# When the late loads are issued, who sums the first layer's filters, and where the set-up for the later layers runs, in an eight-layer hybrid network

**Trace summary.** How to read it: one execution, slowest core, us unless ns; L and a number is a source line. 1 busy time by engine, 2 the same in 40 slices (tenths; PEclk the granted TensorE clock), 3 DMA queues, 4 the chain that set the end, 5 groups by cost and what they waited for, 6 DMA issues and landing times.

```text
span 903.7 us, 10586 instructions; the slowest of 8 cores (886.9 to 903.7 us)
## 1 busy us (share of the span) xinstructions
PE 771.3 (85%) x4141; PEld 397.8 (44%) x4141; DVE 432.3 (48%) x862; ACT 338.0 (37%) x511; POOL 105.7 (12%) x120
## 2 busy tenths in 40 slices
PE   5556688398997979988899797999999998789998
PEld 2445525134444335643444433664344454543443
DVE  3433214649844537635984453643433328934322
ACT  3446522024673034533467303543212246433121
POOL 2044800210000010001000001101000123100000
PEclk9555565579998989999999898996999968999999
DMA  7930000000000000000000002000000000000000
GB/s 163 294 105 1 2 1 0 0 1 1 0 1 1 0 1 1 1 1 0 1 1 1 0 1 93 1 1 1 0 0 1 0 1 1 1 1 1 0 1 12
DMA packets 9974, 15.65 MB, mean 17 GB/s; under 512 B 3970, under 2 KB 6788, under 8 KB 9412
## 3 DMA queue, kind: packets, MB, share of 16 engines
q1 hardware_dynamic: 9924, 14.97, 5.9%
HBM read 14.70 MB, written 0.26 MB: 17 GB/s over the span
## 4 chain that ended last, share of the span: by engine, by line
PE 67%; DVE 14%; issue 8%; ACT 5%; POOL 4%; POOLq 1%; DMA 0%; ACTq 0%; SPq 0%; DVEq 0%; PEldq 0%
PE banks L658 61%; DVE work L1614 5%; POOL delta L2527 3%; ACT L2070 2%; ACT work L2070 2%; PE banks L693 1%; ACT delta L2070 1%; PE banks L802 1%; POOL work L2477 1%; DVE hT L1492 1%; ACT sq L2070 1%; PE banks L762 1%; POOLq L621 1%; PE banks L808 1%; PE banks L1309 0%
## 5 line engine op out<-in xcount | busy, mean ns | idle before, releaser
L2070 ACT ACTIVATE work<-banks 128x512 f32<-128x512 f32 (+8 forms) x266 | 176.0, 679 | 281.1 <-PE banks L658 273.8
L658 PE MATMUL banks<-work,weights 128*128 128x512 f32 (+3 forms) x440 | 213.0, 612 | 7.4 <-DVE work L1824 2.3
L658 PEld LDWEIGHTS banks<-work,weights 128*128 128x128 f32 (+2 forms) x440 | 80.7, 193 | 105.7 <-issue 87.8
L1614 DVE TENSOR_REDUCE work<-banks 128x1 f32<-128x512 f32 (+3 forms) x192 | 113.2, 620 | 28.7 <-PE banks L658 27.5
L658 PE MATMUL banks<-km,qs 128*128 128x512 f32 (+5 forms) x224 | 95.1, 450 | 7.8 <-DVE work L1614 2.7
L658 PE MATMUL banks<-delta 32*32 32x32 f32 (+7 forms) x1072 | 67.4, 297 | 38.9 <-issue 10.8
L1882 DVE TENSOR_TENSOR work<-work,banks 128x512 f32<-128x512 f32 x64 | 44.0, 688 | 100.5 <-ACT work L2070 76.9
L658 PE MATMUL banks<-hT,weights 128*128 128x512 f32 x156 | 82.4, 639 | 1.9 <-ACT work L2070 1.2
L658 PEld LDWEIGHTS banks<-delta 32*32 32x32 f32 (+2 forms) x1072 | 46.1, 166 | 59.7 <-issue 26.8
L658 PE MATMUL banks<-qa,km 128*128 128x512 f32 (+5 forms) x256 | 72.0, 374 | 0.4
L658 PE MATMUL banks<-work 128*32 128x512 f32 (+8 forms) x778 | 66.8, 404 | 4.0 <-ACT work L2070 3.8
(11 more groups left out here) (268 smaller groups left out, 778.5 us busy)
## 6 DMA issues: line engine op xcount, KB each, us to landing
weights<-in_mo_gate SPq DMA_DIRECT2D x1, 2048.0 KB
weights<-in_mo_up SPq DMA_DIRECT2D x1, 2048.0 KB
weights<-in_mo_down SPq DMA_DIRECT2D x1, 2048.0 KB, 10.6
weights<-in_ff_w SPq DMA_DIRECT2D x1, 1024.0 KB
delta<-in_band_qk SPq DMA_DIRECT2D x1, 320.0 KB
delta<-in_band_kq SPq DMA_DIRECT2D x1, 320.0 KB
xT<-in_x SPq DMA_DIRECT2D x1, 256.0 KB, 2.5
weights<-in_win_weight SPq DMA_DIRECT2D x1, 256.0 KB
```

The costliest lines, as they stand in the source:

```text
L658: return pe.matmul(o, lhsT, rhs, start=start, stop=stop, skip_group_check=True)
L1614: dve.tensor_reduce(mx[:, g % 2, n:n + 1], s1[:, i % 2, 0:e - a], AX.X, ALU.max)\
L2070: return act.activation(o, i, fn, **k)
```

**Starting point.**

- three timed runs: 898.16, 900.12, 902.42 us, median 900.12
- the profiled execution: 905.47 us
- its span on the slowest core, core 5: 903.7 us (the others 886.9 to 900.2)
- TensorE busy, span of core 5: 771.3 us (85%), 4141 matmuls
- VectorE, ScalarE, GpSimd busy: 432.3, 338.0, 105.7 us
- packets of the load queue q1: 9924, 14.97 MB

**Reference program.**

```
delta rule (first layer), ffn0, causal attention, ffn1, band attention, moe0, window attention, moe1
```

```
T = inverse of (1 + strictly lower part of (k beta) k^T)      one 32 x 32 matrix per chunk and head
u = T (v beta);  w = T (k beta)
for each chunk:  u2 = u - w S;  o = q S + lower(q k^T) u2;  S = S + k^T u2
```

**Modification.**

- SyncE waits for the second `wu_ready` before the first late load.
- The two groups behind the inverse change places: u first, then w. VectorE transposes u after the first, and copies w after the second; ScalarE's copies of w wait for the second too.
- VectorE computes the whole short filter after its last convolution step, and taps 1 to 8 of the long one in `own_sum`: one before the first join, one after the copies of the first blocks, one after each of the first three levels, three after the turned X is copied. `LATER_TAPS` holds 22 taps. GpSimd adds `own_sum` at the end. ScalarE makes one first product and not two.
- The set-up of `late_ready` becomes GpSimd's body of mix, with a semaphore between the steps. Its first part needs no late load; after that it waits for `loaded_late`. VectorE's, ScalarE's and TensorE's `late_ready` only wait for `loaded_late`.
- `km`, and a new area `kept` for `va`, `mst` and `ones_row`, lie where the first layer has nothing; the window layer's `pn` shares `kept`.

```diff
-LATER_TAPS = [(n, k) for k in range(1, FIRL) for n, length in enumerate((FIRS, FIRL)) if k < length]
+OWN_TAPS = 8
+LATER_TAPS = [(1, k) for k in range(1 + OWN_TAPS, FIRL)]
...
+            sp.wait_ge(sig["wu_ready"], 2)
             for k in LATE_CONSTS:
                 load(late[k], k, loaded_late)
...
-                for src, bank in ((kb_tok, PAIR), (vb_tok, UPDATE)):
+                for src, bank in ((vb_tok, UPDATE), (kb_tok, PAIR)):
...
+                def tap(dst, n, k, step):
+                    at = FIRL - (FIRS, FIRL)[n] + k
+                    column = dw["de_fir"][:, n * FIRS + k:n * FIRS + k + 1]
+                    if step in (1, FIRS + 1):
+                        dve.tensor_scalar(dst, v_all[:, at:at + L], column, None, ALU.mult).then_inc(sig["fir_step"], 1)
+                    else:
+                        dve.wait_ge(*due("fir_step", step - 1))
+                        dve.scalar_tensor_tensor(dst, v_all[:, at:at + L], column, dst, ALU.mult, ALU.add)\
+                            .then_inc(sig["fir_step"], 1)
+                def own_tap(k):
+                    tap(own_sum, 1, k, FIRS + k)
+                dve.wait_ge(*due("values_ready", 1))
+                for k in range(FIRS):
+                    tap(f3[:, 0, :], 0, k, k + 1)
...
+                own_tap(1)
                 dve.wait_ge(*due("gram_done", 2))
                 join(dve, 0).then_inc(sig["joined"], 1)
                 dve.wait_ge(blocks_zero, 4)
                 for c in range(2):
                     dve.tensor_copy(blocks_X[rows_of(c), :, c, :], tiles_X[rows_of(c), :, :]).then_inc(sig["xb_ready"], 1)
+                own_tap(2)
...
+                        own_tap(2 + n)
...
+                for k in range(2 + LEVELS, 1 + OWN_TAPS):
+                    own_tap(k)
                 dve.wait_ge(*due("wu_ready", 1))
+                dve.transpose(u2.rearrange("p c k -> p (c k)"), banks[:, UPDATE, :]).then_inc(sig["ub_ready"], 1)
+                dve.wait_ge(*due("wu_ready", 2))
...
-                act.wait_ge(*due("wu_ready", 1))
+                act.wait_ge(*due("wu_ready", 2))
...
             def late_ready():
                 act.wait_ge(loaded_late, n_late)
-                act.wait_ge(prepared, 3)
-                act.wait_ge(zeroed_km, 3)
...
+                pool.wait_ge(*due("fir_step", FIRS + OWN_TAPS))
+                pool.wait_ge(*due("product_added", len(LATER_TAPS)))
+                pool.tensor_tensor(f3[:, 1, :], f3[:, 1, :], own_sum, ALU.add).then_inc(sig["product_added"], 1)
+
+            def mix(kind):
+                done = [0]
+                def link(ins):
+                    done[0] += 1
+                    ins.then_inc(set_up, 1)
+                    pool.wait_ge(set_up, done[0])
+                link(pool.memset(w_rows[:, :].bitcast(F32), 0.0))
+                link(pool.memset(selectors[:, :].bitcast(F32), 0.0))
+                for row in (0, PART_ROWS):
+                    link(pool.tensor_copy(selectors[row:row + E_FF, :], ident[0:E_FF, 0:E_FF]))
+                link(pool.tensor_copy(ident_b[:, :], ident[:, :]))
                 for n in range(3):
+                    link(pool.memset(km[:, n, :, :].bitcast(F32), 0.0))
                 pool.wait_ge(loaded_late, n_late)
+                for k in mask_b:
+                    link(pool.tensor_copy(mask_b[k][:, :], masks[k]))
+                for kind, bias in part_bias.items():
+                    ...
+                link(pool.memset(va, 1.0))
+                link(pool.memset(mst, 0.0))
+                link(pool.memset(ones_row, 1.0))
```

More of the change, by code:

```diff
@@ L365, in hybrid_network @@
         beta_t = A.take(L)
+        own_sum = A.take(L)
         gram_joins = A.take(LEVELS, L)
@@ L405, in hybrid_network @@
         work = sb("work", [P, WORK_WORDS])
+        km = sb("km", [P, 3, J, L], F32R)
+        kept = Arena(sb("kept", [P, 2 * NT * P + NT * H * 32 + L]))
+        va = kept.take(NT, H, 32)
+        mst = kept.take(2, NT, P)
+        ones_row = kept.take(L, rows=1)
         W = Arena(work)
-        va = W.take(NT, H, 32)
-        mst = W.take(2, NT, P)
-        ones_row = W.take(L, rows=1)
         xf = W.take(L)
@@ L438, in hybrid_network @@
         ex = W.take(3, L + 8)
-        pn = W.take(2, L)
+        pn = Arena(kept.tensor, NT * H * 32).take(2, L)
         ptc = W.take(3, L)
@@ L2043, in late_ready @@
                 dve.wait_ge(loaded_late, n_late)
[L2044 to L2047, removed]
-                for kind, bias in part_bias.items():
-                    columns = lambda t: t.rearrange("p (g k) -> p k g", k=2)
-                    b = columns(w[VARIANT[kind]["pre"] + "_bqk"])
-                    for key in range(2):
-                        link(dve.tensor_scalar(columns(bias[:, :])[:, key, :], b[:, key, :], late["split_cols"][:, key:key + 1],
-                                               late["split_cols"][:, 2:3] if key else None,
-                                               ALU.mult, *((ALU.add,) if key else ())))
-                link(dve.memset(w_rows[:, :].bitcast(F32), 0.0))
-                link(dve.memset(selectors[:, :].bitcast(F32), 0.0))
-                for row in (0, PART_ROWS):
-                    link(dve.tensor_copy(selectors[row:row + E_FF, :], ident[0:E_FF, 0:E_FF]))
-                link(dve.memset(va, 1.0))
-                link(dve.memset(mst, 0.0))
-                link(dve.memset(ones_row, 1.0))
-                dve.sem_inc(prepared, 1)
             run_parts(dve, dict(norm=norm, attend=attend, route=route, moe=moe, solve=solve, mix=mix,
@@ L2336, in first_products @@
                 act.wait_ge(*due("values_ready", 1))
-                for n in range(2):
-                    product(f3[:, n, :], n, 0).then_inc(sig["first_taps"], 1)
+                product(f3[:, 1, :], 1, 0).then_inc(sig["first_taps"], 1)
             def later_products(first, last):
@@ L2528, in solve @@
                         .then_inc(sig["product_added"], 1)
-            def late_ready():
+                pool.wait_ge(*due("fir_step", FIRS + OWN_TAPS))
[12 more added lines that the diff above has]
+                link(pool.tensor_copy(ident_b[:, :], ident[:, :]))
                 for n in range(3):
-                    pool.memset(km[:, n, :, :].bitcast(F32), 0.0).then_inc(zeroed_km, 1)
+                    link(pool.memset(km[:, n, :, :].bitcast(F32), 0.0))
                 pool.wait_ge(loaded_late, n_late)
-                pool.wait_ge(prepared, 3)
+                for k in mask_b:
+                    link(pool.tensor_copy(mask_b[k][:, :], masks[k]))
+                for kind, bias in part_bias.items():
+                    columns = lambda t: t.rearrange("p (g k) -> p k g", k=2)
+                    b = columns(w[VARIANT[kind]["pre"] + "_bqk"])
+                    for key in range(2):
+                        link(pool.tensor_scalar(columns(bias[:, :])[:, key, :], b[:, key, :], late["split_cols"][:, key:key + 1],
+                                                late["split_cols"][:, 2:3] if key else None,
+                                                ALU.mult, *((ALU.add,) if key else ())))
+                link(pool.memset(va, 1.0))
+                link(pool.memset(mst, 0.0))
+                link(pool.memset(ones_row, 1.0))
             def zero_masks(kind):
@@ L2543, in _ @@
                 pool.memset(zero, 0.0).then_inc(blocks_zero, 1)
-            run_parts(pool, dict(norm=norm, attend=attend, route=route, solve=solve, before_moe=zero_masks, late=late_ready))
+            run_parts(pool, dict(norm=norm, attend=attend, route=route, solve=solve, mix=mix, before_moe=zero_masks))
 def kernel(**inputs):
```

27 lines of the change are left out of this document (11 added, 16 removed).

**Effect.** Faster: a run takes 3.2% less time than it did.

The changed kernel takes 870.67 us (median of four runs, 868.72 to 872.27), the kernel before 899.3 us (median of four, 898.16 to 902.42). The ratio is 0.9675 with a 95% interval of 0.9642 to 0.9709. The gain of the medians is 28.6 us, where 874 us were forecast, and a gain of 26.5 (from the 900.12 of the three timed runs known then). The profiled execution of the changed kernel took 871.52 us, 33.95 less than the 905.47 of before: the profiled run of before lay 6.2 above its median, that of after 0.85. On two of the three chips that the experiments ran on, many executions had some cores at a lower granted clock and took some per cent longer, so the experiments are read by the stretches of their traces, and times of single executions stand only beside them.

A forecast was written before the change was run, and what follows sets the result against it. It took late loads delaying TensorE's instruction packets, GpSimd's adds ending solve and VectorE's set-up after mix as the bounds: 7.8 + 6.0 + 13.2 - 0.5 = 26.5 us off 900.12, so 873.6, called 874; range 866 to 884.

The forecast's parts named there:

- three issue stalls: TensorE's waits in solve for nothing the profile shows, 4.61, 2.34 and 3.87 us; later loads were to save 7.8 us.
- fetch at the outputs' tail: Last matmuls of the outputs, now beside the moved loads: a delayed instruction packet was to cost 0.5 us, bounds 0 and 2.8.
- pause before mix: TensorE's idle time between solve and mix, 7.56 us: fewer GpSimd adds were to let mix begin 6.0 us earlier.
- mix itself: Length of mix with GpSimd's memsets beside VectorE: no cost taken, bounds 0 and 2 us.
- set-up: Preparation between mix and the next norm, moved to GpSimd beside mix: 13.2 us to go, bounds 12 and 14.
- Part 1: Solve: issuing the late loads after the second wu group was to shorten TensorE's waits for instruction packets, 7.8 us gained.
- Rival (a): Dense matmuls in solve: issue stalls stay because 127 pairs are used faster than any fetch; 7.8 us lost, 881; chance 0.14.
- Rival (b): Outputs' tail and mix's first block: fetches meet the moved loads, 5.6 us lost, 879; chance 0.10.
- Part 2: The filter in solve: fewer GpSimd adds, VectorE taking taps, so mix begins after VectorE's copies, 6.0 us earlier.
- Rival (c): The norm after mix: without the pause its low-clock stretch may run at 1.0, up to 3.5 us more, 870; chance 0.12.
- Part 3: After mix: VectorE's set-up leaves the path, GpSimd doing it beside mix, 13.2 us gained.
- The cover: GpSimd's set-up was to end near 118 and mix near 149.8, leaving 30 us before any excess was paid.

**Why the prediction was right in its time, and which of its terms were off.**

| term | predicted | measured |
|---|---|---|
| three issue stalls | 7.8 (0 to 10.8) | 8.4 (core 5 against 6); 9.4 by the medians |
| scores matmuls at the higher clock | none | 0.9 |
| levels | none | 0.97 |
| fetch at the outputs' tail | -0.5 (0 to -2.8) | 0 |
| pause before mix | 6.0 (4 to 6) | 6.0 |
| mix itself | 0 (0 to -2) | 4.6; about 1 without the cores at 0.81 |
| set-up | 13.2 (12 to 14) | 13.2 |

**Part 1.** The mechanism stood: the packets of instructions waited behind the late loads. Its size was short. By stall, the prediction said 2.7, 2.3 and 2.8; the rows gave 4.61 - 1.60 = 3.0, 2.34 whole and 3.87 - 0.79 = 3.1. The pair of packet delays (3.9 and 1.1) was a fair price for one stall, and the packets of the changed kernel came 0.9 to 1.2 us after their block began, as it said; but on other cores before the three came to 10.3 to 12.0, and after to 1.5 to 2.5. What it left out is what follows once TensorE isn't starved. The scores' 147 matmuls, 0.53 + 2.48 = 3.01 us of work at 0.5, took 2.07 us: the granted clock reaches 1.0 (2.4 GHz) at 41.6 to 44.3 us on all eight cores, at the scores or just behind them, and did so there on one of eight before. In the changed kernel, core 6:

```profile
36.00:44.70 8.70, 6.00 (x255) 5.35 (x255) 4.82 (x6) 3.63 (x7) 4.66 (x4) 0.62 0.02 5
```

TensorE is busy 6.00 of 8.70 us and the mean clock is 0.62, against 0.50 in the stall of the earlier trace rows. The levels then run partly at the higher clock on most cores (0.97 us by the medians; on core 6 they take 16.73 us, as before). The Trainium skill, "Runtime: NRT & Kernel Launch", section "Instruction fetch mechanics", has the crossing of a block mostly hidden; the runs here disagree where 128 pairs of 32x32 matmuls are used in 1.5 to 2.5 us: 1.5 to 2.5 us of stalls without a load, 10.3 to 12.0 with one. They agree with it in the levels and the recurrence, where blocks last longer and the load cost nothing.

Rival (a), that the stalls stay since a dense block outruns any fetch, was the likeliest rival; the 1.5 to 2.5 us are its share. Rival (b), fetches meeting the loads later, fell: no wait on issue appears in the recurrence or the outputs, and the last 96 matmuls took 1.51 us for 1.50. The 0.5 us taken for it was too much.

**Part 2.** The pause went from 7.56 to 1.56, as worked out, and what is late next is what was named: the outputs, then VectorE's copies (97.78 to 99.17). GpSimd's slack against these copies is 4.8 to 5.6 us over the cores. The prediction gave it 6 us (102.0 against 108.63, so 6.6), of which ScalarE's later wait would spend 1.7, which leaves 4.9. The taps took 0.75 us alone and 1.28 to 1.47 beside a GpSimd tensor_tensor, so the upper bound of 1.4 was reached and passed slightly, but all lay in waits.

The term that was missing is mix. The prediction took it as unchanged apart from the memsets. The first 18 matmuls took 9.5 to 11.1 us on the cores of after and 10.5 to 11.5 before. Their window on core 6 of after:

```profile
99.28:109.80 10.52, 10.51 (x18) 3.08 (x18) 4.31 (x7) 4.68 (x8) 6.70 (x8) 0.77 0.98 318
```

The clock granted here is 0.77 in the mean, with TensorE coming from the outputs after 1.56 us of rest instead of 7.56. Over all kernels but the two with extra matmuls in the recurrence, with the cores at 0.81 left out, mix took 40.2 us in the mean behind the short pause (46 cores, 39 of them under 40) and 41.1 behind a pause of 5.9 to 9 us (28 cores, 12 of them under 40). So about 1 us goes with the shorter pause, and the other 3.6 of the row are put down to the four cores at 0.81. This split is a comparison between kernels and chips, and no edit shows it; the other four cores of before alone had a median of 42.2 us, for 39.7 after. Rival (c) looked for a gain of the clock in the norm, and there was none: last add to norm is 13.2 less and no more.

**Part 3.** The set-up's 13.2 us were right to a tenth. The marks around it came within about 2 us: loads landed at 111.6 (112 predicted), set-up ended at 118.98 (118), second wu group at 67.8 (70), mix began at 99.3 (101). The cover was smaller than said, 23 us and not 30, since mix ended at 141.9 and not at 149.8; it was still large enough. The price of GpSimd's memsets on VectorE was as bounded: VectorE's 128x4 operation took 1.31 us beside them, and TensorE ran its 18 matmuls without a pause.

**The sum.** The forecast's terms came to 26.5; the profiled pair differs by 33.95, and the medians by 28.6, 2.1 more than forecast. Of the stretches, 10.35 + 0.97 for part 1, 0.2 for the recurrence, 5.7 + 1 for part 2 and mix and 13.2 for part 3 make 31.4. So the stretches of a median core gain some 3 us more than the medians of the runs. The slowest of eight cores sets the time, and it lies 7.0 us over the median core in the profiled run of after and 4.5 in that of before, by the dips of 2.5 to 3 us in later blocks; that these take the 3 us back is likely and wasn't shown. The predicted time came out closer than its terms were, and that is chance.

**What stays open.** What sets the level of 0.81. From near 20 us to about 180 us the cores that had it rose from 0.5 to 0.81 only, where the others rose to 1.0. They came in pairs in every trace (0 and 1, 2 and 3, 4 and 5, or 6 and 7). After four kernels it seemed tied to the early load. In all, 18 of 40 cores of kernels with early loads had it and 4 of 72 with late ones; but the kernel before with the second Gram group doubled, loads early, had it on none of 8, and the one with loads in mix had it on 2, as did one with 256-column matmuls added. The kernels also ran on different chips. So it is not shown that the late loads avert it. Where it occurs, mix takes 46 to 48 us for 39.3 to 42.6 (45.4 on six cores without it), and this is the largest unexplained difference between cores.

**What to carry to other kernels.**

Here the packets of instructions waited while the loads filled the DMA engines. Where small dense matmuls use up instructions fastest, look for the waits called issue, and issue bulk loads after that stretch, beside work whose instructions last longer; the end of the loads needs only to stay ahead of what reads them, so a kernel of this sort can take the window between. Cutting a chain on an engine that ends a stage shifts the bound to the next one: write down both ends, and the slack, since edits elsewhere (here the turned order) spend it. A stall can cost more than its length: here the clock rose to 1.0 at the scores once the stalls were short, and the scores took 0.9 us less.

**What was not expected of the hardware.**

- Under the load an additional dense block waited up to 7.95 us (5.8 to 7.95 on the cores), twice the 3.9 seen between two packets before.
- Without the load a block follows the last by 3.4 to 3.7 us, longer than 128 pairs take (1.5 us in the Gram groups, 2.5 in the scores, both at 0.5).
- With the queue free (DMA share 2%) TensorE's clock rose to 1.0 at the scores on 8 of 8 cores; with the load beside it, on 1 of 8 before.
- The load at 96% of the DMA engines' time (286 GB/s) cost the recurrence nothing: 25.0 to 25.9 us from first to last state with it, 24.9 to 25.9 without.
- VectorE's scalar_tensor_tensor of 128x512 from SBUF took 0.75 us alone and 1.28 and 1.47 beside GpSimd's tensor_tensor. The Trainium skill, "GPSIMD Engine Reference", section "1. Specifications", has the two share their SBUF interfaces when VectorE has two SBUF inputs; these rows agree, and put the price near 0.5 to 0.7 us for each.
